# A recommender kernel: the flag test behind the normal result, both single tiles by token, and six fill products at the front

**Profile.** The page is one execution under the profiler, slowest core; times in us unless marked ns, Lnnn a source line. Parts: engine busy times, 40 slices in busy tenths (PEclk is TensorE's granted clock), DMA queues, the critical chain, the costliest instruction groups (busy, mean ns, idle before and its releaser), DMA issues.

```text
span 52.1 us, 1425 instructions
## 1 busy us (share of the span) xinstructions
PE 45.9 (88%) x428; PEld 33.4 (64%) x428; DVE 35.1 (67%) x132; ACT 23.8 (46%) x69; POOL 31.5 (60%) x39
## 2 busy tenths in 40 slices
PE   0999999999999999999999999991899998899600
PEld 0333335888677856987987978960788487587500
DVE  2025994998992799993299899597007949988430
ACT  0094213794597338507518326513260862575200
POOL 5137777777777777777777777777777774000000
PEclk9999999999999999999999999999999999999997
DMA  0499422223222321322232222222232213000000
GB/s 0 71 257 346 135 18 17 13 14 28 17 14 16 14 18 14 24 12 14 15 30 14 16 13 22 13 27 14 15 13 15 13 15 15 5 0 0 0 6 6
DMA packets 2313, 1.70 MB, mean 33 GB/s; under 512 B 1153, under 2 KB 2050, under 8 KB 2306
## 3 DMA queue, kind: packets, MB, share of 16 engines
q0 software_dynamic: 1024, 0.57, 19.0%
q1 hardware_dynamic: 848, 0.50, 3.6%
q10 hardware_dynamic: 434, 0.55, 3.6%
HBM read 1.61 MB, written 0.01 MB: 31 GB/s over the span
## 4 chain that ended last, share of the span: by engine, by line
POOL 39%; PE 20%; issue 15%; DMA 11%; POOLq 4%; ACT 3%; DVE 2%
POOL Z L348 39%; DMA Z<-item_rec,ridx 7%; PE psH L815 5%; DMA rid_sb<-row_ids 4%; POOLq L133 3%; PE psH L825 3%; PE psH L827 3%; PE psH L838 2%; PE psX L803 2%; ACT h L398 2%; PE psH L846 1%; PE psF L782 1%; POOLq L354 1%; PE psId L854 1%; PE psId L852 1%
## 5 line engine op out<-in xcount | busy, mean ns | idle before, releaser
L348 POOL DMA_INDIRECT Z<-user_rec,ridx x16 | 15.4, 962 | 6.5 <-issue 4.6
L348 POOL DMA_INDIRECT Z<-item_rec,ridx x16 | 15.3, 954 | 4.9 <-issue 4.9
L860 PE MATMUL psX<-still 128*128 128x512 bf16 x24 | 8.5, 526 | 1.2 <-DVE still L469 1.2
L815 PE MATMUL psH<-XT,w_sb 101*128 101x256 f32 (+1 forms) x36 | 9.1, 375 | 0.2 <-ACT XT L389 0.2
L398 ACT ACTIVATE h<-psH,facts_sb 128x256 f32<-128x256 f32 (+1 forms) x9 | 4.0, 450 | 8.5 <-PE psH L827 8.5
L627 DVE TENSOR_SCALAR h<-psH,facts_sb 128x256 f32<-128x256 f32 (+1 forms) x8 | 3.6, 449 | 6.0 <-PE psH L815 5.8
L782 PE MATMUL psF<-part,hot 125*128 125x100 bf16 x96 | 7.1, 208 | 0.0
L815 PEld LDWEIGHTS psH<-XT,w_sb 101*128 101x128 f32 x36 | 5.9, 189 | 1.9 <-issue 1.5
L860 PEld LDWEIGHTS psX<-still 128*128 128x128 bf16 x24 | 2.9, 127 | 5.9 <-issue 3.9
L782 PEld LDWEIGHTS psF<-part,hot 125*128 125x128 bf16 x96 | 5.6, 101 | 0.8
L825 PE MATMUL psH<-h,w_sb 128*128 128x256 f32 (+1 forms) x18 | 5.6, 392 | 0.0
(11 more groups left out here) (95 smaller groups left out, 67.9 us busy)
## 6 DMA issues: line engine op xcount, KB each, us to landing
Z<-item_rec SPq DMA_DIRECT2D x64, 0.1 KB
w_sb<-weights ACTq DMA_DIRECT2D x1, 352.0 KB, 4.0
emap<-spread SPq DMA_DIRECT2D x1, 256.0 KB, 3.3
Z<-user_rec,ridx POOLq DMA_INDIRECT x16, 3.2
Z<-item_rec,ridx POOLq DMA_INDIRECT x16, 2.9
tab<-tables ACTq DMA_DIRECT2D x1, 153.0 KB, 3.1
slot_sb<-slots SPq DMA_DIRECT2D x1, 128.5 KB, 3.3
ids<-ints SPq DMA_DIRECT2D x1, 72.0 KB
```

The lines of the kernel that those rows point to most:

```text
L348: pool.indirect_dma_start(out=Z[0:n, t, at:at + run], out_offset=None, in_=table, in_offset=bass.IndirectOffsetOnAxis(ap=ridx[0:n, f, t:t ...
L815: nc.tensor.matmul(psH1[c][:, 0:SIZES[g] * P], w1s[:, c * P:(c + 1) * P], XT[:, tokens(g)], start=True, stop=True).then_inc(h1_done, 1)
L860: nc.tensor.matmul(bank[:, :], still[:, 0:P], still[:, :], start=True, stop=True)
```

**Starting point.**

- median of 3 runs: 54.46 us (54.38 to 57.61)
- the profiled execution's own time: 54.05 us
- its span in the profile: 52.1 us
- mean granted TensorE clock: 0.995 of full speed
- TensorE matmul busy: 45.9 us (88%)
- TensorE weight load busy: 33.4 us (64%)
- VectorE busy: 35.1 us (67%)
- ScalarE busy: 23.8 us (46%)
- GpSimd busy: 31.5 us (60%)
- chain that ended last: POOL 39%, PE 20%, issue 15%, DMA 11%, POOLq 4%, ACT 3%, DVE 2%

**Computes.**

```python
VOCABS = [12500, 6250, 10, 3, 100, 50, 1000, 24, 5]   # user item age gender city category brand hour device
EMB_DIMS = [16, 16, 8, 4, 8, 8, 8, 4, 4]
HIDDEN = [256, 128, 64]
feat = jnp.zeros((b, NUM_FEATURES), dtype=price.dtype)      # sum(VOCABS) + 1 columns
off = 0
for idx, v in zip(ids, VOCABS):
    feat = feat.at[rows, off + idx[:, 0]].set(1.0)
    off += v
feat = feat.at[:, NUM_FEATURES - 1].set(price[:, 0] / 1000.0)
logit_dense = feat @ w_dense + b_dense
square_of_sum = jnp.square(feat @ fm_v)
sum_of_square = jnp.square(feat) @ jnp.square(fm_v)
logit_fm = 0.5 * jnp.sum(square_of_sum - sum_of_square, axis=1)
deep_in = jnp.concatenate([t[i[:, 0]] for t, i in zip(tables, ids)] + [price], axis=1)
h = jax.nn.relu(deep_in @ W1 + b1)
h = jax.nn.relu(h @ W2 + b2)
h = jax.nn.relu(h @ W3 + b3)
return logit_dense + logit_fm + (h @ Wo + bo)[:, 0]
```

**Change tried.**

- VectorE writes the normal result of all tiles before the flag test. The branch behind it writes its own values (`gfm`, `gdeep`, `gy`), and GpSimd stores them over `out` once the normal store has landed. GpSimd waits for the end of the store, which SyncE did before.
- Tiles 14 and 15 both have layer 3 by token, `psLone[0]` and `psLone[1]`; layer 3 by feature, its relu and layer 4 of tile 14 go. Their two bias products run ahead of the transposes of tiles 12, 13 and of tile 14.
- The machine of tiles 14 and 15 is one batch, and the last three machine chains are cut in parts, between which `h1b` of the last groups stands.
- The transposes of tile 15 and its layer 1 come before layer 3 of tiles 12, 13 and before layer 2 of tile 14; ScalarE's order follows.
- Six fill products (128x512 bf16) are added among the first id spreads and lookups, in three pairs.

```diff
@@ -59,7 +59,8 @@
...
 H1, H2, H3 = 256, 128, 64
 PAIR = 2
-SIZES = [PAIR] * (TILES // PAIR - 1) + [1] * PAIR
+LONE = 2
+SIZES = [PAIR] * (TILES // PAIR - 1) + [1] * LONE
 STARTS = [sum(SIZES[:g]) for g in range(len(SIZES))]
...
@@ -72,7 +73,7 @@
...
 FLAG_GROUP = 4
-MACHINE_AFTER = {2: (0, 1), 3: (2, 3), 4: (4,), 5: (5,), 6: (6,), 7: (7,), 8: (8,)}
+MACHINE_AFTER = {2: (0, 1), 3: (2, 3), 4: (4,), 5: (5,)}
 SHARED = 1
...
@@ -111,8 +112,11 @@
...
 FILL_FIRST = 4
 FILL_THIRD = 2
-
-LAST_PAIR = GROUPS - 3
+FILL_SPREADS = 2
+
+LAST_PAIR = GROUPS - LONE - 1
+EARLY_TILES = TILES - LONE
+LONE_COLS = 1 + H3
 FILL_FROM = 4
 FILL_ROWS = 2
...
@@ -218,9 +222,12 @@
...
         rq = sb("rq", [P, TILES])
         sq = sb("sq", [P, TILES])
-        sums = sb("sums", [P, TILES + H3])
-        fm = sums[:, 0:TILES]
+        sums = sb("sums", [P, EARLY_TILES + LONE * LONE_COLS])
+        lone_sums = sums[:, EARLY_TILES:].rearrange("p (t c) -> p t c", t=LONE)
         y = sb("y", [P, TILES])
+        gfm = sb("gfm", [P, TILES])
+        gdeep = sb("gdeep", [P, LONE])
+        gy = sb("gy", [P, TILES])
         gkept = sb("gkept", [P, TILES, NFEAT])
...
@@ -239,7 +246,7 @@
...
         psId = ps("psId", [P, 512])
         psY = psH3[:, P:P + TILES]
-        psLast = psId[:, 0:H3]
+        psLone = (psId[:, 0:H3], psF[(GROUPS - 1) % 2][:, 0:H3])
         psFlag = psF[FLAG_GROUP % 2][0:1, 511:512]
...
@@ -307,9 +314,11 @@
...
         pool_turn = sem("pool_turn")
         gdve_done = sem("gdve_done")
-        last_done = sem("last_done")
+        lone_done = sem("lone_done")
         y_ready = sem("y_ready")
+        gy_ready = sem("gy_ready")
         out_done = sem("out_done")
+        gout_done = sem("gout_done")
         block = ctx.enter_context(nc.Block())
...
@@ -327,9 +336,8 @@
...
                     sp.dma_start(Z[p + i:p + i + 1, LAST_TILE, COL_ITEM:COL_ITEM + REC_RUN],
                                  item_rec[bass.ds(row, 1), :]).then_inc(last_rows_in, 16)
-            sp.wait_ge(y_ready, 2)
+            sp.wait_ge(y_ready, LONE + 1)
             sp.dma_start(out.rearrange("(p t) -> p t", t=TILES), y[:, :]).then_inc(out_done, 16)
-            sp.wait_ge(out_done, 16)
         @block.gpsimd
...
@@ -362,6 +370,11 @@
...
                             in_offset=bass.IndirectOffsetOnAxis(ap=gidx[:, f:f + 1], axis=0),
                         ).then_inc(grow_in, 16)
+                pool.wait_ge(gy_ready, 2)
+                pool.wait_ge(out_done, 16)
+                pool.dma_start(out.rearrange("(p t) -> p t", t=TILES), gy[:, :]).then_inc(gout_done, 16)
+                pool.wait_ge(gout_done, 16)
+            pool.wait_ge(out_done, 16)
         @block.scalar
...
@@ -445,11 +458,10 @@
...
             h2_relu(a)
             h1_relu(b, 0)
+            xt_copy(c)
             h3_relu(a)
-            xt_copy(c)
+            h1_relu(c, 0)
             h2_relu(b)
-            h1_relu(c, 0)
-            h3_relu(b)
             h2_relu(c)
...
@@ -627,9 +639,12 @@
...
                                         0.0, ALU.add, ALU.max).then_inc(h1b_ready, 1)
-            def machine(groups):
-
-                ts = slice(STARTS[groups[0]], STARTS[groups[-1]] + SIZES[groups[-1]])
+            def tiles_of(groups):
+                return slice(STARTS[groups[0]], STARTS[groups[-1]] + SIZES[groups[-1]])
+
+            def machine_sums(groups):
+
+                ts = tiles_of(groups)
                 n = ts.stop - ts.start
                 dve.wait_ge(brand_ready, 2 * (groups[-1] + 1))
...
@@ -641,19 +656,31 @@
...
                                                  kept[:, ts, :].unsqueeze(3).to_broadcast([P, n, 2, MACH]), ALU.mult))
                 dve.wait_ge(dve_done, m)
-                m = mark(nc.vector.reduce_sum(terms[:, ts, TERM_SUM, :],
-                                              terms[:, ts, 0:TERM_SUM, :].rearrange("p t s c -> p t c s"), AX))
+                return mark(nc.vector.reduce_sum(terms[:, ts, TERM_SUM, :],
+                                                 terms[:, ts, 0:TERM_SUM, :].rearrange("p t s c -> p t c s"), AX))
+
+            def machine_squares(groups, m):
+                ts = tiles_of(groups)
                 dve.wait_ge(dve_done, m)
                 factors = terms[:, ts, TERM_ROWS:TERMS, 0:E]
...
                 dve.wait_ge(dve_done, m)
                 mark(nc.vector.reduce_sum(rq[:, ts], squares[:, ts, 0:2].rearrange("p t f c -> p t (f c)"), AX))
-                m = mark(nc.vector.reduce_sum(sq[:, ts], squares[:, ts, 2], AX))
+                return mark(nc.vector.reduce_sum(sq[:, ts], squares[:, ts, 2], AX))
+
+            def machine_fm(groups, m):
+                ts = tiles_of(groups)
                 dve.wait_ge(dve_done, m)
                 m = mark(nc.vector.tensor_tensor(sq[:, ts], sq[:, ts], rq[:, ts], ALU.subtract))
                 dve.wait_ge(dve_done, m)
-                return mark(nc.vector.scalar_tensor_tensor(out=fm[:, ts], in0=sq[:, ts], scalar=0.5,
+                fm = sums[:, ts] if ts.stop <= EARLY_TILES else lone_sums[:, :, 0]
+                return mark(nc.vector.scalar_tensor_tensor(out=fm, in0=sq[:, ts], scalar=0.5,
                                                            in1=terms[:, ts, TERM_SUM, E], op0=ALU.mult, op1=ALU.add))
+
+            def machine(groups):
+                m = machine_sums(groups)
+                m = machine_squares(groups, m)
+                return machine_fm(groups, m)
             last_numbers()
...
@@ -674,11 +701,9 @@
...
             _, compared = weights_of_features()
             price_terms()
-            for g in range(1, GROUPS):
-                if g >= SHARED:
-                    h1b(g)
-                if g + 2 < GROUPS and g != LAST_PAIR:
-                    brand_block(g + 2)
+            for g in range(1, LAST_PAIR):
+                h1b(g)
+                brand_block(g + 2)
                 if g == LAST_PAIR - 1:
                     brand_block(GROUPS - 1)
...
@@ -689,8 +714,33 @@
...
                 if g in MACHINE_AFTER:
                     m = machine(MACHINE_AFTER[g])
+            a, b, c = LAST_PAIR, LAST_PAIR + 1, LAST_PAIR + 2
+            m = machine_sums((a,))
+            h1b(a)
+            m = machine_squares((a,), m)
+            m = machine_fm((a,), m)
+            h1b(b)
+            m = machine_sums((b, c))
+            m = machine_squares((b, c), m)
+            h1b(c)
+            m = machine_fm((b, c), m)
             dve.wait_ge(dve_done, m)
+            dve.wait_ge(deep_done, GROUPS - LONE)
+            nc.vector.tensor_tensor(y[:, 0:EARLY_TILES], psY[:, 0:EARLY_TILES], sums[:, 0:EARLY_TILES], ALU.add)\
+              .then_inc(y_ready, 1)
+
+            def lone(i):
+
+                dve.wait_ge(lone_done, i + 1)
+                m = mark(nc.vector.scalar_tensor_tensor(out=lone_sums[:, i, 1:], in0=psLone[i],
+                                                        scalar=0.0, in1=worow, op0=ALU.max, op1=ALU.mult))
+                dve.wait_ge(dve_done, m)
+                at = EARLY_TILES + i
+                nc.vector.reduce_sum(y[:, at:at + 1], lone_sums[:, i, :], AX).then_inc(y_ready, 1)
+
+            lone(0)
+            lone(1)
             with dve.If(outside_found > 0):
...
@@ -733,18 +783,17 @@
...
                     chain(nc.vector.reduce_sum(gs[:, :], gsumsq[:, :], AX))
                     chain(nc.vector.tensor_tensor(gs[:, :], gs[:, :], gq[:, :], ALU.subtract))
-                    chain(nc.vector.scalar_tensor_tensor(out=fm[:, bass.ds(t, 1)], in0=gs[:, :], scalar=0.5,
+                    chain(nc.vector.scalar_tensor_tensor(out=gfm[:, bass.ds(t, 1)], in0=gs[:, :], scalar=0.5,
                                                          in1=gsum[:, 0, E:E + 1], op0=ALU.mult, op1=ALU.add))
                     assert at[0] - before == steps
-            early = TILES - SIZES[-1]
-            dve.wait_ge(last_done, 1)
-            m = mark(nc.vector.scalar_tensor_tensor(out=sums[:, TILES:], in0=psLast, scalar=0.0, in1=worow,
-                                                    op0=ALU.max, op1=ALU.mult))
-            dve.wait_ge(deep_done, GROUPS - 1)
-            nc.vector.tensor_tensor(y[:, 0:early], psY[:, 0:early], fm[:, 0:early], ALU.add).then_inc(y_ready, 1)
-            dve.wait_ge(dve_done, m)
-            nc.vector.reduce_sum(y[:, early:], sums[:, early:], AX).then_inc(y_ready, 1)
+                before_last = step[0] + TILES * steps
+                step[0] = before_last
+                link(nc.vector.reduce_sum(gdeep[:, :], lone_sums[:, :, 1:], AX))
+                nc.vector.tensor_tensor(gy[:, 0:EARLY_TILES], psY[:, 0:EARLY_TILES], gfm[:, 0:EARLY_TILES],
+                                        ALU.add).then_inc(gy_ready, 1)
+                nc.vector.tensor_tensor(gy[:, EARLY_TILES:], gdeep[:, :], gfm[:, EARLY_TILES:],
+                                        ALU.add).then_inc(gy_ready, 1)
         @block.tensor
...
@@ -846,13 +895,19 @@
...
```

(32 more changed lines are left out.)

**Forecast.** Row gathers set the pace earlier; in the last 5 us TensorE is nearly full, handing short steps to ScalarE and VectorE. 0.25 + 0.27 + 0.25 - 0.2 - 0.05 = 0.5 us, from 54.46 to about 53.9 us, range 53.1 to 54.6.

**Effect.** The edit cost 6.1% of the run time.

| | before | after |
|---|---|---|
| median | 54.79 us (54.38 to 57.61, 4 runs) | 58.16 us (57.65 to 58.51, 4 runs) |
| ratio after / before | | 1.061, 95% interval 1.045 to 1.077 |
| profiled execution: time, span | 54.05, 52.1 us | 58.51, 56.6 us |
| last result of VectorE ends | 49.91 us | 50.87 us |
| from there to the end of the span | 2.2 us | 5.7 us |

What follows compares the result with a forecast made beforehand.

Steps and rivals of the forecast that it cites:

- Output store and landing stay: End of the kernel: the output store and its landing were taken as unchanged, with no term in the sum.
- VectorE's flag test behind the result: Gap of 0.31 us between last product and VectorE's start: moving the branch behind the result was to gain 0.27 us.
- The last product and the gap behind it: End of the chain: last product to end at about 48.87, not 49.12 (0.25 us), and VectorE's later start shortened (0.27 us).
- The bias product early and tile 14's product inside the relu: TensorE after layer 2 of the last tile: last product to end at about 48.87 instead of 49.12, gaining 0.25 us.
- The transposes and layer 1 of tile 15 moved up: Last tile: rows there near 44.9, so layer 1 runs earlier; together with joining the two machine chains, 0.25 us gain.
- The bias products ahead of the transposes: TensorE before the late transposes: two products of about 0.36 us each, partly falling into waits; charged 0.2 us.
- The fills: Six fills cost TensorE 1.3 to 1.8 us, nearly all taken up by the 1.33 us row wait; charged 0.05 us.
- the strongest way to the slower side: Fills push TensorE past the gathers by 0.5 us beyond the wait, and machine work delays layer 1: about 55.0 us.
- Its other part: Last tile: batched machine work delays the second half of layer 1 by 0.5 us, part of the 55.0 us case.

**Why the prediction was wrong.**

The main cause of the outcome is where the program's end waits. The prediction took the output store, its landing and what follows as unchanged ("Output store and landing stay") and gave 53.9 us, at most 54.6; measured were 58.16 us, against 54.79 us before. That step failed, twice.

**GpSimd's last wait: 2.7 us.** The change moves the wait for the store's landing from SyncE to GpSimd. GpSimd's block ends with a drain, and its first drain behind the 32 row gathers costs 2678 ns. In the kernel before that drain stood in the queue from 29.2 us and was over at 46.3 us, while TensorE worked; in the changed kernel it stands behind the wait, begins at 53.3 us and nothing covers it. With SyncE's wait put back and all else of the change kept, the kernel took 54.94 us in place of 58.16; it stood 0.85 us above the kernel before in its job, where the change had stood 3.4 us above. The kernel before with GpSimd's wait as its only edit took 56.82 us against 54.09 us and showed the same 2678 ns. With one more drain ahead of the wait the last drain took 41 ns and the kernel 55.15 us. At the start of the program, ahead of all gathers, a drain of GpSimd took 188 ns. No run leaves the gathers out, so that they are the reason is inferred from these figures.

The Trainium skill ("VectorE: DVE Perf Modes", section "The DRAIN you can't avoid") says that the drains which the runtime puts into its preamble and postamble take about 12 ns, on all five engines. At the start of this program they took 7 to 10 ns on four engines. That figure does not carry over to the drain at the end of the kernel's own block: there GpSimd's took 2678 ns behind its gathers.

**VectorE's flag test behind the result: about 1.1 us.** It was to give 0.27 us. It gave none, since in the new order VectorE waits for the last product anyway: with the test put back ahead, VectorE's last but one operation started at 49.51 us, with the test behind at 49.48 us. And it lengthened the landing of the store. VectorE goes on to its branch and the end of its block just when the result is stored; one 8 KB packet of instructions then moves between the store's first and last packets, and the store's last packets come right behind it. From issue to landing the store took 2.3 us in the changed kernel (2.3 to 2.6 us in the variants with the test behind the result), 1.6 us before and 1.4 us with the test put back ahead. That last kernel, whose branch also lacks the second store of GpSimd, took 53.76 us, 0.25 us less than the kernel before beside it (mean of two executions, 54.01 us), where the same kernel with the test behind the result took 0.85 us more than its own (54.94 against 54.09): about 1.1 us for the place of the test. The longer landing, 0.9 to 1.2 us, is most of that. That the fetch moves with the place of the test is shown; which instruction starts it no record names, and that it delays the store is inferred from the order of the packets.

The Trainium skill ("Runtime: NRT & Kernel Launch", section "Instruction fetch mechanics") says that a taken branch whose target is not in the engine's current window forces a DMA fetch; the traces agree in so far as the fetch came ahead of the store's packets with the branch ahead of the result (at 48.9 us, a microsecond ahead of the store's issue, and in the kernel before at 50.0 us, 0.8 us ahead of its first packets), and among them with the branch behind it. The Trainium skill ("DMA: Bandwidth & Descriptors", section "Queues, rings and completion order") says that a DMA engine takes the queues' packets in turn, a whole packet at a time; that fits store packets that come right behind an 8 KB instruction packet of 0.31 us.

**The last product and the gap behind it: near in size, partly for another reason.** The bias product early and tile 14's product inside the relu were to give 0.25 us, and the test's place 0.27 us. From the end of layer 2 of the last tile to VectorE's first operation on it, it was 1.35 us before and 0.91 us in the trace of the new order without fills: 0.44 us. 0.15 us of it are TensorE's (the product ends 0.89 us after layer 2, not 1.04), 0.29 us the gap between the product and VectorE's operation (0.02 us, not 0.31). That gap closed with the test ahead too, since VectorE's machine work was over at 47.71 us in place of 48.79; so this share is the work of the machine's new batch, not of the test's place.

**The transposes and layer 1 of tile 15 moved up: wrong sign.** They were to give 0.25 us. But layer 1 of tile 15 now stands ahead of layer 2 of tile 14, both layers 2 write one PSUM bank, and so layer 2 of tile 15 waits for a relu that had been hidden: it ended at 48.57 us in place of 48.08. That cancels the gain above (VectorE's first operation on the last product at 49.48 against 49.43 us). Nor did the transposes themselves come earlier in that trace: 45.48 us against 45.47 before, as the rows landed only at about 45.3 us (an estimate: the last gather began at 42.91 us and took 2.4 us to land). With layer 2 of tile 14 put back ahead, the kernel took 0.3 us more than the kernel before beside it, where with the order of the change it took 0.85 us more. From the transposes of the last tile to the issue of the store it was 4.26 us in that kernel's trace, in place of 4.51 us. So the place of layer 1 costs 0.25 us by the traces and about 0.5 us by the times; the size stays open between these.

**The bias products ahead of the transposes: not tested.** They were charged 0.2 us. No run takes them out; in the trace without fills they stand at 40.49 and 43.23 us, 0.43 us each.

**The fills: right.** They were charged 0.05 us, since the wait for gathered rows would take them up. With and without them, SyncE waiting in both, the kernel took 54.94 and 54.92 us, and the transposes that had waited for rows ran at 36.33 us with the fills and 36.30 us without. That was also the main part of the strongest way to the slower side that the prediction named, and it did not come. Its other part, VectorE's half of the relu of the last tile's layer 1 held up by the batched machine work, did come in the trace of the changed kernel (0.43 us: product over at 47.84, relu at 48.27 us), but cost nothing, as that relu was over at 48.61 us and layer 2 of the last tile waited for the relu of tile 14 until 48.70 us.

**What to carry to other kernels.**

Which engine waits last matters: GpSimd, which had issued the gathers, had a drain of 2.7 us to pay at its block's end, so let another engine wait for the output, or drain early under cover of other work. Something put behind the result is not free: here it brought a DMA for instructions into the store's 1.5 us, so read the records from the last compute instruction to the end of the span as carefully as those before it. And when two stages share a PSUM bank (TensorE's accumulation memory), moving another stage ahead of the first can bring a hidden relu onto the chain.

**What the runs showed of the hardware that was not expected.**

- The drain of GpSimd took 2678 ns to the nanosecond in two different kernels, 8 and 10 us after GpSimd had ended its last gather; 41 ns when a drain had gone before. So it isn't a wait for gathers still under way; what it does in that time stays open. At the start of the program, ahead of all gathers, it took 188 ns (in the kernel before):

```profile
L1057 POOLq DRAIN  x1: 188/188/188, 0.3 to 0.3; - x1
```

- The clock. In the profiled execution of the changed kernel, the first 20 fill products took 5.82 us, in the kernel before 7.44 us (the granted clock was 1.00 in both); TensorE then stood idle for 1.2 us, until 8.21 us, for VectorE's slot numbers. The granted clock (the last column but two below) then fell to 1.2 GHz at about 10.8 us and rose again at about 14.2 us. The six fills of the change, three pairs around that time, did not prevent it. The stretches at 10 to 12 and 12 to 14 us; the columns are length, busy time of PE, PEld, DVE, ACT and POOL with their instructions, granted clock, DMA share and GB/s:

```profile
10.00:12.00 2.00, 1.67 (x22) 1.35 (x21) 1.97 (x5) 1.99 (x4) 1.68 (x2) 0.69 0.33 15
12.00:14.00 2.00, 2.00 (x24) 1.25 (x21) 1.10 (x6) 0.13 (x2) 1.39 (x3) 0.50 0.18 12
```

Here 0.50 of full speed is the level of 1.2 GHz, 1.00 that of 2.4 GHz. In the profiled execution with the six fills left out the first 20 took 6.61 us, TensorE stood idle for 0.2 us only, and there was no such stretch. In the one with only SyncE's wait put back TensorE was idle for 1.17 us until 8.15 us, and the clock was 0.50 between 12 and 14 us; in the one with the flag test put back ahead it was idle for 0.80 us until 8.07 us, and the clock stayed at 1.00. Of the eight kernels' traces only the two with the longest idle time there have such a stretch at this place. That suggests a link and is no proof of one.
